# A long convolution's float32 products replaced by three bfloat16 products

**Profile.** How to read it: one execution, slowest core, us unless ns; L and a number is a source line. 1 busy time by engine, 2 the same in 40 slices (tenths; PEclk the granted TensorE clock), 3 DMA queues, 4 the chain that set the end, 5 groups by cost and what they waited for, 6 DMA issues and landing times. The chain is left out here.

```text
span 1159.7 us, 24854 instructions
## 1 busy us (share of the span) xinstructions
PE 1043.6 (90%) x9168; PEld 778.6 (67%) x9247; DVE 870.4 (75%) x1596; ACT 701.3 (60%) x1139; POOL 599.5 (52%) x635
## 2 busy tenths in 40 slices
PE   5999997689997999688999989798998799999997
PEld 5777775634443767366777766497665788888884
DVE  5589998779988787767888888598865455555538
ACT  4565772879985656467888876385354245455531
POOL 5444445334445345358888887303685255555520
PEclk9999999789999999879999999658999899999999
DMA  8573531879886213222222220384796477778879
GB/s 313 177 252 125 164 109 29 156 204 230 228 222 161 76 58 108 81 65 55 57 57 56 56 56 2 113 338 175 201 229 245 146 235 242 246 231 284 312 269 349
DMA packets 133706, 194.62 MB, mean 168 GB/s; under 512 B 67990, under 2 KB 70204, under 8 KB 132792
## 3 DMA queue, kind: packets, MB, share of 16 engines
q1 hardware_dynamic: 117256, 149.45, 42.2%
q0 software_dynamic: 8544, 24.68, 6.9%
q10 hardware_dynamic: 7792, 18.96, 5.1%
HBM read 127.47 MB, written 44.48 MB: 148 GB/s over the span
## 5 line engine op out<-in xcount | busy, mean ns | idle before, releaser
L470 PE MATMUL ps_y<-kv,toep 128*128 128x288 f32 x640 | 156.6, 407 | 4.4 <-PEq L173 2.2
L470 PEld LDWEIGHTS ps_y<-kv,toep 128*128 128x128 f32 x640 | 121.1, 190 | 39.3 <-DMA toep<-taps_padded 3.9
L1684 POOL TENSOR_TENSOR vw<-at_pf,kw 128x1024 bf16<-128x1024 f32 x64 | 136.6, 2135 | 2.7 <-ACT kw L1744 2.7
L164 POOL TENSOR_TENSOR kv<-kx 128x1024 f32<-128x1024 f32 x32 | 60.6, 1895 | 85.5 <-DVE outT L524 37.6
L2670 POOL DMA_INDIRECT expert_results<-e_yo,target x47 | 70.1, 1492 | 55.1 <-ACT e_yo L2721 55.1
L1740 ACT ACTIVATE at_pf<-ps_st 128x1024 f32<-128x1024 f32 x64 | 65.5, 1024 | 40.6 <-PE ps_st L1880 36.6
L1791 DVE TENSOR_REDUCE at_negmax<-ps_s 128x4 f32<-128x1024 f32 x64 | 78.4, 1225 | 2.8 <-PE ps_s L1841 0.9
L1141 PEld LDWEIGHTS ps_eg<-e_xT,e_w 128*128 128x128 bf16 x1128 | 68.9, 100 | 15.1 <-issue 2.8
L1141 PE MATMUL ps_eg<-e_xT,e_w 128*128 128x128 bf16 x1128 | 73.0, 223 | 4.0 <-DVE e_xT L2782 4.0
L1141 PE MATMUL ps_eu<-e_xT,e_w 128*128 128x128 bf16 x1128 | 72.5, 222 | 0.0
L2775 DVE COPY e_w<-expert_weights 128x4096 bf16 x47 | 57.7, 1227 | 18.2 <-issue 18.2
(11 more groups left out here) (445 smaller groups left out, 3053.6 us busy)
## 6 DMA issues: line engine op xcount, KB each, us to landing
e_parts<-down_parts SPq DMA_DIRECT2D x47, 512.0 KB
w_raw<-in_L_ffn_w ACTq DMA_DIRECT2D x32, 512.0 KB, 4.3
toep<-taps_padded SPq DMA_DIRECT2D x32, 256.0 KB, 3.7
f_draw<-in_L_ffn_rw SPq DMA_DIRECT2D x16, 512.0 KB, 4.5
down_parts<-f_dparts SPq DMA_DIRECT2D x16, 512.0 KB, 2.9
expert_weights<-expert_results SPq DMA_DIRECT2D x16, 512.0 KB, 9.7
x_res<-in_x SPq DMA_DIRECT2D x4, 1024.0 KB
c_in<-in_ctx SPq DMA_DIRECT2D x4, 1024.0 KB, 14.2
```

What stands on the lines that cost most here:

```text
L164: pool.tensor_tensor(pairs[:, :, :, 0:HD0], x[:, :, 0:HD0].unsqueeze(2).broadcast_to([P, ROWS_N, WIDE, HD0]), sliding_rows(x, 0, 1, WIDE), ...
L470: last = pe.matmul(y[:, l * B:(l + 1) * B, :, WIDE - 1:], toep[h % 2][:, (DC - 1 - l + m) * P:(DC - l + m) * P], kv[h % 2][:, m * B:(m + 1 ...
L1684: pool.tensor_tensor(pl[u % 4][:, :, :, :], pf[u % 2][:, :, :, :], ph[u % 4][:, :, :, :], ALU.subtract)\
```

**Old kernel.**

| | before |
|---|---|
| time, median of 3 | 1157.3 us (1156.02 to 1158.63) |
| the profiled execution's span | 1159.7 us |
| TensorE, VectorE, ScalarE, GpSimd busy over the span | 90%, 75%, 60%, 52% |
| first start of a convolution product, last start | 35.8 us, 194.3 us |
| VectorE in one head, reading PSUM | 1.23, 0.95, 0.42 us |
| VectorE in one head, reading SBUF alone | 1.22, 0.68, 0.42 us |
| GpSimd in one head (1024 and 128 elements) | 1.90, 0.46 us |
| products waiting for `toep` to be loaded | 6.1 us in 9 times |

**Task.**

```python
x = x + _L0_xattn_ref(ctx_2048, ctx_2048, _layernorm(x, axis=-1), L0_xattn_ssm_kernel, L0_xattn_D, 8)

def _L0_xattn_ref(k, v, q, ssm_kernel, D, head_dim):
    ...
    kv = jnp.einsum('bhil,bhjl->bijhl', k_, v_)
    kv_f = jnp.fft.rfft(kv, n=fft_size)
    kernel_f = jnp.fft.rfft(ssm_kernel, n=fft_size)
    y = jnp.fft.irfft(kv_f * kernel_f, n=fft_size)[..., :L]
    out = y + kv * D[None, None, None, :, None]
    out = jnp.einsum('bijhl,bhil->bjhl', out, q_)
```

**Patch.** The taps are stored as a bfloat16 upper part and a bfloat16 remainder. The pair products stay float32; their upper 16 bits are read in place as bfloat16, with a step of two, and GpSimd subtracts them from the products to make a bfloat16 remainder `kv_lo`. Each float32 product becomes three bfloat16 products. The squares (8 of the 36 pairs) move from GpSimd to ScalarE. GpSimd's wait on the output is taken out, `toep` has three places, and the raw weight pieces have four places and not five.

```diff
+TOEPS = 3
+
 class FirstHeads:
     def __init__(self, k, sb):
-        self.toep = [sb(f"toep{i}", [P, D], F32) for i in range(2)]
+        self.toep = [sb(f"toep{i}", [P, 2, D], BF16) for i in range(TOEPS)]
...
+        self.kv_lo = [sb(f"kv_lo{i}", [P, ROWS_N, WIDE, HD0 + 1], BF16) for i in range(2)]
...
+    def kv_hi(self, h):
+        return self.kv[h % 2][:, :, :, :].bitcast(BF16)[:, :, :, 1::2]
...
+    def square_k(self, act, ctxT, h):
+        act.activation(self.kv[h % 2][:, :, 0, 0:HD0], head_of(ctxT, h), ACT.Square).then_inc(self.squared, 1)
 
     def multiply_pairs(self, pool, h):
         pool.wait_ge(self.kx_ready, h + 1)
         x, pairs = self.kx[h % 2], self.kv[h % 2]
-        pool.tensor_tensor(pairs[:, :, :, 0:HD0], x[:, :, 0:HD0].unsqueeze(2).broadcast_to([P, ROWS_N, WIDE, HD0]),
-                           sliding_rows(x, 0, 1, WIDE), ALU.mult).then_inc(self.kv_ready, 1)
+        pool.tensor_tensor(pairs[:, :, 1:, 0:HD0], x[:, :, 0:HD0].unsqueeze(2).broadcast_to([P, ROWS_N, WIDE - 1, HD0]),
+                           sliding_rows(x, 1, 1, WIDE - 1), ALU.mult).then_inc(self.kv_ready, 1)
         pool.tensor_tensor(pairs[:, :, :, HD0], x[:, :, 0:WIDE], x[:, :, WIDE:HD0], ALU.mult).then_inc(self.kv_ready, 1)
+
+    def low_pairs(self, pool, h):
+        pool.wait_ge(self.kv_ready, 3 * h + 2)
+        pool.wait_ge(self.squared, h + 1)
+        pool.tensor_tensor(self.kv_lo[h % 2][:, :, :, :], self.kv[h % 2][:, :, :, :], self.kv_hi(h), ALU.subtract)\
+            .then_inc(self.kv_ready, 1)
...
-RAW_PIECES = 5
+RAW_PIECES = 4
...
             for h in range(H0):
                 extend_y(h)
+                if h + 2 < H0:
+                    first.square_k(act, ctxT, h + 2)
...
                 if h >= 2:
                     pool.wait_ge(conv_done, h - 1)
-                if h >= 6:
-                    pool.wait_ge(out_ready, h - 5)
                 first.multiply_pairs(pool, h)
+                first.low_pairs(pool, h)
...
-                pe.wait_ge(kv_ready, 2 * h + 2)
+                pe.wait_ge(kv_ready, 3 * h + 3)
+                parts = [first.kv_hi(h), first.kv_lo[h % 2][:, :, :, :]]
...
                 for l in range(DC):
                     for m in range(l + 1):
-                        last = pe.matmul(y[:, l * B:(l + 1) * B, :, WIDE - 1:], toep[h % 2][:, (DC - 1 - l + m) * P:(DC - l + m) * P],
-                                         kv[h % 2][:, m * B:(m + 1) * B, :, :], start=(m == 0), stop=(m == l))
+                        last = three_products(pe, y[:, l * B:(l + 1) * B, :, WIDE - 1:],
+                                              [toep[h % TOEPS][:, s, (DC - 1 - l + m) * P:(DC - l + m) * P] for s in range(2)],
+                                              [a[:, m * B:(m + 1) * B, :, :] for a in parts], m == 0, m == l)
```

More of the change, by code:

```diff
@@ L140, in sliding_rows @@
     return sliding(a[:, :, :], first, [2 * HD0, ROWS_N], [step, n], [1, HD0])
+TOEPS = 3
 class FirstHeads:
     def __init__(self, k, sb):
-        self.toep = [sb(f"toep{i}", [P, D], F32) for i in range(2)]
+        self.toep = [sb(f"toep{i}", [P, 2, D], BF16) for i in range(TOEPS)]
         self.kx = [sb(f"kx{i}", [P, ROWS_N, 2 * HD0], F32) for i in range(2)]
         self.kv = [sb(f"kv{i}", [P, ROWS_N, WIDE, HD0 + 1], F32) for i in range(2)]
-        self.toep_loaded = [k.semaphore("a_toep0"), k.semaphore("a_toep1")]
-        self.kx_ready, self.kv_ready = k.semaphore("a_kx"), k.semaphore("a_kv")
+        self.kv_lo = [sb(f"kv_lo{i}", [P, ROWS_N, WIDE, HD0 + 1], BF16) for i in range(2)]
+        self.toep_loaded = [k.semaphore(f"a_toep{i}") for i in range(TOEPS)]
+        self.kx_ready, self.kv_ready, self.squared = k.semaphore("a_kx"), k.semaphore("a_kv"), k.semaphore("a_ksq")
     def load_toep(self, k, sp, h):
-        row = k.scratch["taps"][h:h + 1, 0:D]
-        src = bass.AP(tensor=row.tensor, offset=row.offset, ap=[[1, P], [1, D]])
-        sp.dma_start(self.toep[h % 2][:, :], src).then_inc(self.toep_loaded[h % 2], 16)
+        row = k.scratch["taps"][h:h + 1, 0, 0:D]
+        src = bass.AP(tensor=row.tensor, offset=row.offset, ap=[[1, P], [PAD + D, 2], [1, D]])
+        sp.dma_start(self.toep[h % TOEPS][:, :, :], src).then_inc(self.toep_loaded[h % TOEPS], 16)
+    def kv_hi(self, h):
+        return self.kv[h % 2][:, :, :, :].bitcast(BF16)[:, :, :, 1::2]
     def repeat_k(self, act, ctxT, h):
         act.activation(in_halves(self.kx[h % 2]), head_twice(ctxT, h), ACT.Copy).then_inc(self.kx_ready, 1)
+    def square_k(self, act, ctxT, h):
+        act.activation(self.kv[h % 2][:, :, 0, 0:HD0], head_of(ctxT, h), ACT.Square).then_inc(self.squared, 1)
     def multiply_pairs(self, pool, h):
@@ L182, in stage_transposes @@
         taps = sb("taps", [H0, PAD + D], F32)
+        tap_parts = sb("tap_parts", [H0, 2, PAD + D], BF16)
         forwards = sb("taps_forwards", [H0, D], F32)
@@ L215, in _ @@
             sp.wait_ge(taps_stored, 16)
-            for h in range(2):
+            for h in range(TOEPS):
                 first.load_toep(k, sp, h)
-            for h in range(2):
+            for h in range(TOEPS):
                 sp.wait_ge(first.toep_loaded[h], 16)
@@ L249, in _ @@
             first.multiply_pairs(pool, 0)
+            first.low_pairs(pool, 0)
         @block.tensor
@@ L278, in _ @@
         def _(act):
-            act.wait_ge(taps_ready, 3)
-            act.dma_start(k.scratch["taps"], taps[:, :]).then_inc(taps_stored, 16)
+            act.wait_ge(taps_ready, 5)
+            act.dma_start(k.scratch["taps"], tap_parts[:, :, :]).then_inc(taps_stored, 16)
             def context(t):
@@ L296, in _ @@
             first.repeat_k(act, ctxT, 0)
+            first.square_k(act, ctxT, 0)
             for t in range(12, NT):
@@ L305, in _ @@
             dve.tensor_tensor(taps[:, D - 1:D], forwards[:, 0:1], skip[:, :], ALU.add).then_inc(taps_ready, 1)
+            dve.wait_ge(taps_ready, 3)
+            dve.tensor_copy(tap_parts[:, 0, :], taps[:, :]).then_inc(taps_ready, 1)
+            dve.wait_ge(taps_ready, 4)
+            dve.tensor_tensor(tap_parts[:, 1, :], taps[:, :], tap_parts[:, 0, :], ALU.subtract).then_inc(taps_ready, 1)
             def look(i):
@@ L346, in stage_long_conv @@
         sb = lambda name, shape, dt: ctx.enter_context(nc.sbuf_tensor(name, shape, dt))
-        toep, kv, toep_loaded, kv_ready = first.toep, first.kv, first.toep_loaded, first.kv_ready
+        toep, toep_loaded, kv_ready = first.toep, first.toep_loaded, first.kv_ready
         qx = [sb(f"qx{i}", [P, ROWS_N, 2 * HD0], F32) for i in range(2)]
@@ L366, in _ @@
         def _(sp):
-            for h in range(2, H0):
-                sp.wait_ge(conv_done, h - 1)
+            for h in range(TOEPS, H0):
+                sp.wait_ge(conv_done, h - TOEPS + 1)
                 first.load_toep(k, sp, h)
@@ L405, in repeat_k @@
                 if h >= 2:
-                    act.wait_ge(kv_ready, 2 * (h - 1))
+                    act.wait_ge(kv_ready, 3 * (h - 2) + 2)
                 first.repeat_k(act, ctxT, h)
@@ L419, in _ @@
             repeat_k(1)
+            first.square_k(act, ctxT, 1)
             for m in range(RAW_PIECES):
@@ L461, in _ @@
                 y = blocks(Y[h % 2])
-                pe.wait_ge(toep_loaded[h % 2], 16 * (h // 2 + 1))
-                pe.wait_ge(kv_ready, 2 * h + 2)
+                pe.wait_ge(toep_loaded[h % TOEPS], 16 * (h // TOEPS + 1))
+                pe.wait_ge(kv_ready, 3 * h + 3)
+                parts = [first.kv_hi(h), first.kv_lo[h % 2][:, :, :, :]]
                 if h >= 2:
@@ L3041, in program @@
 def program(nc, ins, out):
-    scratch = {"taps": nc.dram_tensor("taps_padded", [H0, PAD + D], F32, kind="Internal").ap(),
+    scratch = {"taps": nc.dram_tensor("taps_padded", [H0, 2, PAD + D], BF16, kind="Internal").ap(),
                "b1": nc.dram_tensor("b1_split", [len(B1_COPIES), FC, P], BF16, kind="Internal").ap(),
```

**After the run.** Change in run time: +3.8%.

The changed kernel takes 1201.49 us (median of 4 runs, 1200.96 to 1202.72), against 1157.42 us before, measured beside it: a ratio of 1.038, 95% interval 1.0367 to 1.0392, 44.1 us slower. That lies in the predicted range of 1160 to 1203 us, near its upper end; 1184 had been forecast.

What follows compares the result with a forecast made beforehand. GpSimd's work and VectorE's two-SBUF-input additions, excluding each other, would bound the convolution at some 5.7 us a head. The 24 us over 32 heads and 2.5 us at the start made 1157.3 + 26.5, about 1184 us; range 1160 to 1203.

Steps and rivals of the forecast that it cites:

- TensorE would stop binding: In the convolution, thirty bfloat16 passes cut TensorE from 4.9 to 3.9 us a head, below VectorE's 4.5 us.
- A bfloat16 pass of 288 columns: TensorE's new convolution pass, estimated at 0.13 us from 0.23 us for 512-column feed-forward passes; thirty make 3.9 us a head.
- GpSimd's lengths: GpSimd's convolution work per head: 1.5 us for 768 elements, 0.46 us, and about 2.1 us for the new subtraction; 4.1 us.
- GpSimd and VectorE shutting each other out: In the convolution, GpSimd's 4.1 us and VectorE's 2.3 us of two-SBUF-input additions a head cannot run side by side.
- The head's time: One convolution head: 4.1 + 2.3 = 6.4 us, less overlap, some 5.7 us against 4.95; 24 us more over 32 heads.
- start-up that overlaps: About 0.1 us still overlapping at each meeting of GpSimd and a VectorE addition, taking a head from 6.4 to some 5.7 us.
- The first head's delay: The first head's square and subtraction add 2.5 us before the convolution's first product.
- The other side: Additions and GpSimd interleave with little loss, VectorE binds at 4.5 us a head, about 1147 us; faster was given 0.11.

**Why the prediction was right, and where its size was off.**

The main cause, measured: the change put a subtraction of 2.1 us a head on GpSimd, and GpSimd's two-input instructions and VectorE's additions of two SBUF operands do not run at the same time: an addition that takes 1.21 us alone took 2.75 when it began during the subtraction, and ended 1.07 us after it. VectorE is in the convolution's path and was held by it. With these additions replaced by reductions that read one SBUF operand and write as many elements (half of the terms left out), and nothing else altered, the changed kernel took 1152.4 us, 0.7% less than the kernel before beside it (1161.0); with the additions it took 1201.5, 3.8% more (beside 1157.4).

- **TensorE would stop binding: right.** It was idle for 39.7 us, waiting for VectorE. With float32 products put back and the subtraction kept, the kernel took 1210.1 us (one run): the slowdown does not need the new products.
- **A bfloat16 pass of 288 columns was put at 0.13 us, from contiguous 512-column passes; it takes 0.148** (three in 0.445 us at full granted clock), 4.45 us a head and not 3.9. That is off the path in the changed kernel, but where the exclusion was taken away TensorE set the pace, at 4.47 us a head.
- **GpSimd's lengths were right.** Put at 1.5, 0.46 and 2.1 us, they measured 1.47, 0.46 and 2.11 where nothing held them.
- **GpSimd and VectorE shutting each other out: right, and the step that mattered.** The forecast read it off one pair of rows at the convolution's end, 2.13 against 1.29 us for the same instruction. The Trainium skill's page "SBUF — State Buffer", section "Who interferes with whom", has a VectorE instruction with two SBUF inputs contend with GpSimd's reads, and `tensor_reduce` never contend. This case agrees on both: the 1024-element addition measured 1.86 us on average in the changed kernel, the reduction in its place 1.21.
- **The head's time was the term that was mis-sized: 5.7 us forecast, 6.4 measured** (19.29 us for three heads, from one start of GpSimd's multiplication at 116.29 to that at 135.58). The forecast had summed 4.1 us of GpSimd and 2.3 us of additions to 6.4, and then taken 0.7 us off for start-up that overlaps; at its own 0.1 us a meeting that would take seven meetings in a head. Only about 0.14 us overlaps where an addition is held: it ended 1.07 us after the subtraction that held it, being 1.21 us long. Over all heads VectorE's first products follow each other by 6.3 us (31 steps from 44.3 to 239.9 us), against 4.96 before; 1.35 us more in each of 31 steps is about 42 of the 44.1 us, where the forecast had 24. And the picture of two engines that take turns without a gap was wrong: GpSimd was idle for 45.9 us, mostly waiting for TensorE, while VectorE was busy without a break from 120 to 240 us. That the time still fell inside the range, 1.5 us below its upper end, is owed to the width of the range. What counts is how long VectorE is held in each head. With GpSimd's old wait on the output put back this could be read directly: GpSimd starts with the products that read PSUM, the first addition is held for 1.82 us, and the head takes 6.22 us, the forecast's 6.4 less 0.2. The kernel took 1196.2 us (one run), 35.2 above the old one beside it.
- **The amount of work is not all.** With the subtraction cut to a sixteenth, GpSimd had about as much to do as before the change, and the kernel still took 1174.7 us, 13.7 above the old one beside it. The old kernel started GpSimd as VectorE turned to PSUM; in this one, with faster products and no wait on the output, GpSimd starts at another time in some heads, so that its multiplications meet the additions. The forecast had said that this wait keeps GpSimd beside VectorE's products, but its loss had no term of its own. With the wait back, and the faster products and the whole subtraction kept, GpSimd started with VectorE's products again.
- **The first head's delay was put at 2.5 us; the first product starts 1.5 us later** (37.3 against 35.8 us). From GpSimd's first multiplication to TensorE's first pass it is 2.1 us more (4.9 against 2.8): the size was nearly right, and GpSimd happened to start 0.6 us earlier in the profile of the changed kernel.

The other side, additions and GpSimd interleaving with little loss for 1147 us, did not come about; 1152.4 us with one-input instructions shows about what it would have been worth. (The forecast's own terms, 0.45 us less in each of 32 heads and 2.5 us more at the start, make 1145 and not 1147.)

Left open: why a head in mid-convolution costs a little more in the changed kernel (6.4 us, averaged over three heads in which the order of the starts differs from head to head) than with the wait put back (6.2, the same in each). Both hold VectorE. Open too is how much of the 13.7 us that stay without most of the subtraction the wait alone would take away. No run separates these.

**What to carry to other kernels.**

Before moving elementwise work to GpSimd, count it against the time in which VectorE does *not* run instructions with two SBUF inputs; here that was 2.4 us a head beside products that read PSUM, and the work grew from 2.4 to 4.1. Idle time of GpSimd (48% of the span before the change) is not room of that kind. A wait that seems to hold an engine back for nothing may keep it in phase with its neighbour: putting it back here set GpSimd's multiplications beside the products that read PSUM again, and the kernel was then 35.2 us slower than the old one and not 44.1 (one run).

**What was not expected of the hardware.**

Reading every second 16-bit element of the float32 pair products as the moving operand cost TensorE nothing that can be seen: 335 ns a pass on average against 334 for the contiguous remainder.

TensorE's granted clock fell to half (1.2 of 2.4 GHz) after some of its waits in the changed kernel. Between 130.7 and 133.5 us it was 0.50, and three passes took 0.80 us and not 0.445; the engine had stood idle for 2.94 us until 129.35 and had then run about a microsecond at 1.00. The length of the wait alone does not decide it: after waits of the same 2.94 us, which ended at 148.81 and 213.93, the clock stayed at 1.00, and after one of 1.94 us that ended at 174.54 it fell. With the wait on the output put back, TensorE's idle times within the convolution stayed at 1.6 us or less and the clock at 1.00 (40 to 200 us), and the kernel was still 35.2 us slower than the old one: most of the slowdown does not need the lower clock. Whether the lower clock shifted GpSimd's starts in the changed kernel, and so had some part in the rest, is not shown.
